# Cross attention: the last tile of keys holds 32 keys four times, and its four heads share one score product and one bank

## The chip, the cores and the metric

The kernel runs on one core of a Trainium2 chip. The metric is the device time of one execution in microseconds (us). Five engines matter: TensorE (PE; its weight loads are listed as PEld), VectorE (DVE), ScalarE (ACT), GpSimd (POOL) and SyncE (SP), which issues the DMAs.

## The reference

A two-layer decoder over x of 1024 rows by 128 and a context of 6404 rows by 128. The change touches layer 0's cross attention, with 16 heads of width 8. Cut to what matters:

```python
q = larope(heads(layernorm(x) @ Wq + bq))        # 16 heads, 1024 x 8
k, v = heads((ctx @ Wkv + bkv))                  # 16 heads, 6404 x 8; k is rotated too
scores = q @ k.T * scale, masked by mask_BxS2    # 1024 x 6404 for each head
out = softmax(scores) @ v                        # then @ Wo + bo, added to x
```

## The kernel before

The program runs six stages one after another, with a barrier of all engines between them: linear attention, this cross attention, a mixture of 8 experts, an LSTM step, a latent attention and a mixture of 32 experts.

The cross attention has four blocks. `context_keys` (lines 264 to 515) loads the context in 17 groups of three tiles of 128 rows, projects keys and values, rotates the keys and lays them out as `key_rows`: for each group g of four heads a 128-row array, in which head h owns rows 32h to 32h+31 (`ROW` = 32), and one column per key. SP issues the loads in a fixed order: weights, tables, two loads of mask bytes (lines 323 and 324), then the rows (lines 329 to 332). TensorE waits for all of `s_load` before its first product. 6404 keys are 50 tiles of 128 and 4 keys more, so the 51st tile is loaded from row 6276 on: it holds 124 keys that tile 50 had already, whose mask is put to zero by `fresh` (line 460), and 4 new ones.

A second block makes the queries, and `attend` (lines 636 to 836) is the loop. Ahead of it VectorE waits for `head_rows` (a 0/1 table of which row belongs to which head), packs the queries of each group, TensorE turns them, and VectorE keeps them as `query_rows`.

The loop is unrolled and its order is written out in the code. There are 8 passes (4 groups of heads by 2 halves of 512 queries). A pass has 51 tiles by 4 heads = 204 slots. A slot is one score product: 128 keys by 512 queries of one head, from 32 rows, into one bank of PSUM (line 693). Three slots are a unit, 68 in a pass and 544 in all. ScalarE does a unit's exponential in one instruction of 128 x 1536 (line 767). The scores use banks 0 to 2 and 3 to 5 in turn, so the products of unit u wait for the exponential of unit u-2. TensorE's step for unit u is: its three score products, then the weighing (line 702) of each tile whose last slot lies in unit u-2. To weigh a tile is four products, one for each head, each adding value columns times exponentials to that head's 32 rows of bank 6 or 7; each shows as two instructions in the trace. At the 50th tile of a pass `open_sums` zeroes the next pass's bank (line 711), and at the fourth tile of the next pass `turn_sums` turns the sums (line 717) that VectorE copied (line 826):

```python
for u in range(NU + 2):
    if u < NU:
        scores(u)
    ...
    for tile in range(NTILES):
        if (tile * G0 + G0 - 1) // WIDE == u - 2:
            ...
            weigh(tile)
```

The last block projects the result and adds it to x.

Of the kernel before, what the change touches and what calls it, by code (L numbers as in the profile page):

```python
# [263 lines left out]
def context_keys(nc, kept, ps, a, stack):  # L264
# [10 lines left out]
    with ExitStack() as own:  # L275
# [39 lines left out]
        with nc.Block() as block:  # L315
            @block.sync
            def _(sp):
                mask_rows = a["mask_BxS2_bf1"][0]
                sp.dma_start(w_kv[:, :], a["L0_xattn_Wkv"]).then_inc(s_load, 16)
                sp.dma_start(rope[:, :, :, :], a["rope_k"]).then_inc(s_load, 16)  # L320
                sp.dma_start(b_kv[:, :], spread(a["L0_xattn_bkv"])).then_inc(s_load, 16)
                sp.dma_start(fresh[:, :], a["fresh"]).then_inc(s_load, 16)
                sp.dma_start(mask_u8[:, 0:NK - 1], mask_rows[0:(NK - 1) * P].rearrange("(t p) -> p t", p=P)).then_inc(s_load, 16)
                sp.dma_start(mask_u8[:, NK - 1:NK], columns(mask_rows[LAST:LC])).then_inc(s_load, 16)
                for j in range(NI):
                    if j >= 2:
                        sp.wait_ge(s_turn, j - 1)
                    if j < NI - 1:
                        sp.dma_start(rows[j % 2][:, :, :], ctx[j * U0 * P:(j + 1) * U0 * P, :].rearrange("(t p) c -> p t c", p=P)).then_inc(s_rows[j % 2], 16)
                    else:  # L330
                        sp.dma_start(rows[0][:, 0:U0 - 1, :], ctx[j * U0 * P:(NK - 1) * P, :].rearrange("(t p) c -> p t c", p=P)).then_inc(s_rows[0], 16)
                        sp.dma_start(rows[0][:, U0 - 1, :], ctx[LAST:LC, :]).then_inc(s_rows[0], 16)
                sp.wait_ge(s_load, 6 * 16)

            @block.tensor
            def _(pe):
                def turn_rows(j, k):
                    for n in range(U0):
                        last = nc.tensor.transpose(ps[:, 0, n * P:(n + 1) * P], rows[k][:, n, :], ident[:, :])
                    last.then_inc(s_turn, 1)  # L340

                def project(j):
                    if later(j, 1):
                        pe.wait_ge(s_kv_kept, j)
                    pe.wait_ge(s_turned, j + 1)
                    for n in range(U0):
                        last = nc.tensor.matmul(ps[:, 1 + n, 0:2 * P], turned[:, n, :], w_kv[:, :], start=True, stop=True)
                    last.then_inc(s_kv, 1)

                def turn_keys(j, k):  # L350

                    pe.wait_ge(s_second, j + 1)
                    pe.wait_ge(s_low, j + 1)
                    pe.wait_ge(s_packed, j + 1)
                    for n in range(U0):
                        if later(j, 1):
                            pe.wait_ge(s_keys_kept, j * U0 + (n - U0 + 1))
                        for g in range(NG):
                            last = nc.tensor.matmul(ps[:, 4 + n, g * P:(g + 1) * P],
                                                    packed[k][:, n, g * G0:(g + 1) * G0, :].rearrange("p h r -> p (h r)"),  # L360
                                                    unit[:, :], start=True, stop=True)
                        last.then_inc(s_keys, 1)

                def each(j, k):
                    project(j)
                    if isinstance(j, int):
                        if j + 1 < NI:
                            pe.wait_ge(s_rows[1 - k], 16 * ((j + 1) // 2 + 1 + (j + 1 == NI - 1)))
                            turn_rows(j + 1, 1 - k)
                    else:  # L370
                        pe.wait_ge(s_rows[1 - k], (j + (1 + k)) * 8 + 8)
                        turn_rows(j + 1, 1 - k)
                    if later(j, 2):
                        turn_keys(j - 2, k)

                pe.wait_ge(s_load, 6 * 16)
                pe.wait_ge(s_rows[0], 16)
                turn_rows(0, 0)
                steps(pe, each)
                turn_keys(NI - 2, 1)  # L380
                turn_keys(NI - 1, 0)
# [67 lines left out]
            def _(dve):  # L449
# [5 lines left out]
                    step(nc.vector.tensor_copy(flat, turned[:, 0, 0:1].to_broadcast([P, U0 * NG * G0 * ROW])), s_ones)  # L455
                    step(nc.vector.tensor_scalar(packed[k][:, :, :, 3 * D0:3 * D0 + 2], packed[k][:, :, :, 3 * D0:3 * D0 + 2].bitcast(F32), 1.0, None, ALU.add), s_ones)
                step(nc.vector.memset(best[:, :, :], 0.0), s_ones)
                dve.wait_ge(s_load, 6 * 16)
                step(nc.vector.tensor_copy(mask[:, :], mask_u8[:, :]), s_mask)
                step(nc.vector.tensor_scalar(mask[:, NK - 1:NK], mask[:, NK - 1:NK], fresh[:, 0:1], None, ALU.mult), s_mask)  # L460
                step(nc.vector.tensor_scalar(mask_bias[:, :], mask[:, :], -MASKED, MASKED, ALU.mult, ALU.add), s_mask)
# [174 lines left out]
def attend(nc, kept, ps, a, scaled, guard, attended, flag):  # L636

    key_rows, values, ident = kept["key_rows"], kept["values"], kept["ident"]  # L640
    WIDE = 3
    UNITS = NK * G0 // WIDE
    RING = 6
    NPASS = 2 * NG
    NU, NTILES = NPASS * UNITS, NPASS * NK

    def slot(c):

        return c // (NK * G0), c // G0 % NK, c % G0

    with ExitStack() as own:
        m = Memory(nc, own, "loop")
        head_rows = m.sb("head_rows", [P, G0])
        query_rows = m.sb("query_rows", [P, NG, T], F32R)
        key_tile = [m.sb(f"key_tile{n}", [P, G0, P], F32R) for n in range(2)]
        exps = m.sb("exps", [P, RING, WIDE, HALF])
        packed = exps[:, 0:2, :, :].rearrange("p u w c -> p (u w c)")[:, 0:T].rearrange("p (t h r) -> p t h r", h=G0, r=ROW).bitcast(F32R)
        sums = [m.sb(f"sums{n}", [P, HALF]) for n in range(2)]
        inverse = m.sb("inverse", [P, NT // 2, G0])
        zero = m.sb("zero", [P, 1])  # L660
        row_max, chunk_max, new_guard = m.sb("row_max", [P, NT, G0]), m.sb("chunk_max", [P, NT, G0]), m.sb("new_guard", [P, NT, G0])
        s_load, s_set, s_constant, s_high, s_packed, s_turned, s_queries = (m.sem(n) for n in (
            "loaded", "set", "constant_rows", "high", "packed", "queries_turned", "queries"))
        s_score, s_exp, s_weighted = (m.sem(n) for n in ("scores", "exps", "weighted"))
        s_sums, s_back, s_inv, s_norm = (m.sem(n) for n in ("sums", "sums_turned", "inverse", "normalised"))
        x_alone, x_scores, x_max, x_pack, x_packed, x_turned, x_step = (m.sem(n) for n in (
# [10 lines left out]
        with nc.Block() as block:  # L677
# [6 lines left out]
            def _(pe):  # L684
                def scores(u):

                    if u >= 2:
                        pe.wait_ge(s_exp, u - 1)
                    for n in range(WIDE):
                        p, t, h = slot(WIDE * u + n)  # L690
                        g, b = divmod(p, 2)
                        rows = slice(h * ROW, (h + 1) * ROW)
                        last = nc.tensor.matmul(ps[:, WIDE * (u % 2) + n, :], key_rows[rows, g, t * P:(t + 1) * P],  # L693
                                                query_rows[rows, g, b * HALF:(b + 1) * HALF], start=True, stop=True)
                    last.then_inc(s_score, 1)

                def weigh(tile):
                    p, t = divmod(tile, NK)
                    g = p // 2
                    for h in range(G0):  # L700
                        c = tile * G0 + h
                        last = nc.tensor.matmul(ps[h * ROW:h * ROW + D0 + 1, 6 + p % 2, :], values[:, t, g * G0 + h, :],  # L702
                                                exps[:, c // WIDE % RING, c % WIDE, :], start=False, stop=t == NK - 1,
                                                skip_group_check=True)
                    last.then_inc(s_weighted, 1)
# [18 lines left out]
                with pe.Fori(0, NG) as g:  # L724
# [3 lines left out]
                    with pe.If(bits > SAFE_BITS):  # L728
# [10 lines left out]
                        pe.wait_ge(x_packed, g + 1)  # L739
                        turn_queries(x_turned)  # L740

                pe.wait_ge(s_queries, NG)
                open_sums(0)
                for u in range(NU + 2):
                    if u < NU:
# [2 lines left out]
                        pe.wait_ge(s_exp, u - 1)  # L748
                    for tile in range(NTILES):

                        if (tile * G0 + G0 - 1) // WIDE == u - 2:
                            p, t = divmod(tile, NK)
                            if t == 3 and p:
                                turn_sums(p - 1)
                            if t == NK - 2 and p + 1 < NPASS:
                                open_sums(p + 1)
                            weigh(tile)
# [3 lines left out]
            def _(act):  # L761
                for u in range(NU):
                    act.wait_ge(s_score, u + 1)
                    if u >= RING:

                        act.wait_ge(s_weighted, (WIDE * (u - RING) + WIDE - 1) // G0 + 1)
                    nc.scalar.activation(exps[:, u % RING, :, :], ps[:, WIDE * (u % 2):WIDE * (u % 2) + WIDE, :], ACT.Exp).then_inc(s_exp, 1)  # L767

            @block.vector
            def _(dve):  # L770
# [2 lines left out]
                step(nc.vector.memset(packed[:, :, :, 3 * D0 + 3:ROW].bitcast(F32), 0.0), s_constant)  # L773
                step(nc.vector.memset(packed[:, :, :, 3 * D0 + 2:3 * D0 + 3].bitcast(F32), 1.0), s_constant)
                dve.wait_ge(s_load, 16)
                bits = nc.vector.value_load(flag[0:1, 1:2].bitcast(I32))


# [1126 lines left out]
def shape_constants():  # L1905
# [11 lines left out]
    def picks(experts, hidden):  # L1917
# [3 lines left out]
        return ((rows == unit) | (rows == unit + 32)).astype(np.float32).reshape(P, -1, P)  # L1921

    p = np.arange(P)
    keys = np.stack([t * P + p if t < NK - 1 else LAST + p for t in range(NK)], axis=1)
    return {
        "ident": np.eye(P, dtype=np.float32),
        "tri": np.triu(np.ones((P, P), np.float32)),
        "rope_q": angles(np.stack([t * P + p for t in range(NT)], axis=1), T),
        "rope_k": angles(keys, LC),
        "fresh": (p >= REPEATED).astype(np.float32)[:, None].copy(),  # L1930
        "order8": before(8),
        "order4": before(4),
        "picks0": picks(8, 176),
# [34 lines left out]
```

## Time and profile before

| | us |
|---|---|
| three runs | 2797.97, 2807.65, 2794.25; median 2797.97 |
| the profiled execution's own time | 2795.86 |
| its span in the profile | 2794.0 |
| TensorE, ScalarE, VectorE busy | 2457.2, 1991.7, 1048.7 |
| the loop, start of its first and of its last exponential | 207.7, 944.5 |

Times within the profile count from the start of the span. Busy time of TensorE is modelled from pipelined products. In part 5 of the page "busy" is time in which at least one instruction of the group ran: where instructions overlap, the count times the mean is more.

### The profile page before, as it was taken

Reading aid. Unit: us, or ns where it says so; the run is one execution under the profiler, and the core shown is the slowest. Engines: PE = TensorE matmul, PEld = TensorE weight load, DVE = VectorE, ACT = ScalarE, POOL = GpSimd, SP = SyncE. Lnnn points to the kernel's source line nnn. Section 1 sums busy time; section 2 is a strip of 40 time slices with the busy share of each in tenths; the row PEclk is TensorE's granted clock in tenths of the full one; section 3 lists DMA queues with packets and bytes.
Section 4 is the critical chain, followed back from the end, with each engine's and each line's share of the span. In section 5 each row is a group of like instructions: output and inputs, shape, how many; then the busy total and the mean of one; then the engine's idle time right before and its main releaser. Section 6 shows DMA issues by size and latency. Waiting matters only on the chain. (4 is left out here: it accounts for less than half of the span.)

```text
span 2794.0 us, 33118 instructions
## 1 busy us (share of the span) xinstructions
PE 2457.2 (88%) x12882; PEld 1587.2 (57%) x12882; DVE 1048.7 (38%) x1569; ACT 1991.7 (71%) x1821; POOL 75.1 (3%) x85
## 2 busy tenths in 40 slices
PE   4848888888888793599999999998999999999979
PEld 3632222222222381278777777887777777778858
DVE  4850000000000256544454454444544545444454
ACT  1529999999999723478678576776786776777831
POOL 0510000000000001000000000000000000000000
PEclk8759999999999895699999999999999999999989
DMA  2100000000000102000000000000000000000010
GB/s 31 39 3 1 1 1 1 1 1 1 1 1 1 52 1 57 2 1 1 4 1 1 5 1 1 4 1 5 0 1 5 1 1 4 1 2 1 1 64 8
DMA packets 36631, 21.55 MB, mean 8 GB/s; under 512 B 14304, under 2 KB 33472, under 8 KB 36352
## 3 DMA queue, kind: packets, MB, share of 16 engines
q1 hardware_dynamic: 36480, 19.31, 2.7%
q8 instruction: 122, 2.00, 0.3%
q14 instruction: 29, 0.24, 0.0%
HBM read 18.78 MB, written 0.52 MB: 7 GB/s over the span
## 5 line engine op out<-in xcount | busy, mean ns | idle before, releaser
L1849 DVE TENSOR_TENSOR hed_exps_low<-hed_exps,hed_exps_high 128x1024 fp32r<-128x1024 f32 x472 | 587.0, 1244 | 775.5 <-ACT hed_exps_high L1667 775.3
L767 ACT ACTIVATE loop_exps<-ps 128x1536 f32<-128x1536 f32 x544 | 733.4, 1710 | 26.8 <-PE ps L693 26.8
L1662 ACT ACTIVATE hed_exps<-ps,hed_minus 128x1024 f32<-128x1024 f32 x472 | 527.5, 1117 | 214.0 <-PE ps L1530 213.8
L1667 ACT ACTIVATE hed_exps_high<-ps,hed_minus 128x1024 fp32r<-128x1024 f32 x472 | 527.8, 1118 | 117.9 <-PE ps L1543 117.1
L702 PE MATMUL ps<-loop_exps,ctx_values 128*9 128x512 f32 x3264 | 428.5, 597 | 0.3 <-ACT loop_exps L767 0.3
L1543 PE MATMUL ps<-hed_exps_high,lat_z_rows_high 128*128 128x512 f32 x944 | 372.4, 394 | 6.1 <-DVE hed_exps_low L1849 6.1
L1543 PE MATMUL ps<-hed_exps_low,lat_z_rows_high 128*128 128x512 f32 x944 | 376.3, 399 | 0.0
L1543 PE MATMUL ps<-hed_exps_high,lat_z_rows_low 128*128 128x512 f32 x944 | 374.4, 397 | 0.0
L693 PEld LDWEIGHTS ps<-loop_query_rows,ctx_key_rows 32*128 32x128 f32 x1632 | 102.8, 182 | 476.3 <-ACT loop_exps L767 460.0
L1530 PE MATMUL ps<-hed_r_media_high,lat_z_cols_high 128*128 128x512 f32 x816 | 339.4, 416 | 30.6 <-ACT hed_exps_high L1667 16.9
L693 PE MATMUL ps<-loop_query_rows,ctx_key_rows 32*128 32x512 f32 x1632 | 275.0, 498 | 81.7 <-ACT loop_exps L767 79.8
L1530 PE MATMUL ps<-hed_r_media_low,lat_z_cols_high 128*128 128x512 f32 x816 | 329.6, 404 | 7.6 <-issue 7.6
L1530 PE MATMUL ps<-hed_r_media_high,lat_z_cols_low 128*128 128x512 f32 x816 | 324.2, 397 | 0.0
L826 DVE COPY loop_sums<-ps 128x512 f32<-128x512 f32 x8 | 5.5, 692 | 689.1 <-PE ps L702 689.1
L1543 PEld LDWEIGHTS ps<-hed_exps_high,lat_z_rows_high 128*128 128x128 f32 x944 | 179.7, 190 | 53.9 <-DVE hed_exps_low L1849 8.7
L1543 PEld LDWEIGHTS ps<-hed_exps_low,lat_z_rows_high 128*128 128x128 f32 x944 | 178.6, 189 | 42.6
L1543 PEld LDWEIGHTS ps<-hed_exps_high,lat_z_rows_low 128*128 128x128 f32 x944 | 179.2, 190 | 39.8
L1530 PEld LDWEIGHTS ps<-hed_r_media_high,lat_z_cols_high 128*128 128x128 f32 x816 | 155.7, 191 | 78.6 <-ACT hed_exps_high L1667 21.7
L1530 PEld LDWEIGHTS ps<-hed_r_media_low,lat_z_cols_high 128*128 128x128 f32 x816 | 156.1, 191 | 46.6 <-issue 15.3
L1530 PEld LDWEIGHTS ps<-hed_r_media_high,lat_z_cols_low 128*128 128x128 f32 x816 | 155.7, 191 | 36.7
L702 PEld LDWEIGHTS ps<-loop_exps,ctx_values 128*9 128x9 f32 x3264 | 48.4, 88 | 105.2 <-issue 103.2
L1096 ACT ACTIVATE mix_silu<-ps 128x1024 f32<-128x1024 f32 (+1 forms) x31 | 31.9, 1028 | 83.9 <-PE ps L994 83.9
(332 smaller groups left out, 1939.6 us busy)
## 6 DMA issues: line engine op xcount, KB each, us to landing
ctxb_rows<-in_ctx SPq DMA_DIRECT2D x16, 192.0 KB, 2.4
mix_picks_in<-in_picks SPq DMA_DIRECT2D x1, 1024.0 KB, 9.9
mix_w_in<-in_mix_expert_gate SPq DMA_DIRECT2D x1, 768.0 KB, 5.9
mix_w_in<-in_mix_expert_up SPq DMA_DIRECT2D x1, 768.0 KB, 7.6
mix_w_in<-in_L_ffn_exp_gate SPq DMA_DIRECT2D x1, 704.0 KB, 4.8
mix_w_in<-in_L_ffn_exp_up SPq DMA_DIRECT2D x1, 704.0 KB, 6.4
mix_picks_in<-in_picks SPq DMA_DIRECT2D x1, 704.0 KB, 7.7
mix_w_down<-in_L_ffn_exp_down SPq DMA_DIRECT2D x1, 704.0 KB, 9.2
```

What stands on the lines that cost most here:

```text
L693: last = nc.tensor.matmul(ps[:, WIDE * (u % 2) + n, :], key_rows[rows, g, t * P:(t + 1) * P], query_rows[rows, g, b * HALF:(b + 1) * HALF] ...
L702: last = nc.tensor.matmul(ps[h * ROW:h * ROW + D0 + 1, 6 + p % 2, :], values[:, t, g * G0 + h, :], exps[:, c // WIDE % RING, c % WIDE, :], ...
L767: nc.scalar.activation(exps[:, u % RING, :, :], ps[:, WIDE * (u % 2):WIDE * (u % 2) + WIDE, :], ACT.Exp).then_inc(s_exp, 1)
L826: nc.vector.tensor_copy(sums[p % 2][:, :], ps[:, 6 + p % 2, :]).then_inc(s_sums, 1)
L1096: nc.scalar.activation(silu[i % 2][0:k, :], bank[0:k, 0:T], ACT.Silu).then_inc(s_silu, 1)
L1530: last = nc.tensor.matmul(ps[:, 2 * (t % 2) + c, :], z_cols[zp][:, t * P:(t + 1) * P], group[rp][:, c * HALF:(c + 1) * HALF], start=n == 0 ...
L1543: last = nc.tensor.matmul(ps[:, (4 if t < NM else 6) + c, :], z_rows[zp][:, t, :], e[t % 2][:, c * HALF:(c + 1) * HALF], start=t == first ...
L1662: nc.scalar.activation(exps[t % 2][:, :], pair, ACT.Exp, bias=minus[:, 0:1]).then_inc(s_exp, 1)
L1667: nc.scalar.activation(high[t % 2][:, :], pair, ACT.Exp, bias=minus[:, 0:1]).then_inc(s_high, 1)
L1849: nc.vector.tensor_tensor(low[t % 2][:, :], exps[t % 2][:, :], high[t % 2][:, :].bitcast(F32), ALU.subtract).then_inc(s_low, 1)
```

## The change

The last tile now holds the last 32 keys (rows 6372 to 6403) four times, once for each head of a group. The mask bytes and the rows of that tile are loaded by four DMAs of 32 partitions each instead of one of 128; `fresh_edge` masks all but the last 4 keys of every copy. Ahead of the loop VectorE makes `edge`: the last tile's key columns times `head_rows`, so that columns 32h to 32h+31 keep head h's rows alone; and it multiplies the last tile's values by the same table, so that head h weighs only its own copy. One product of all 128 rows then gives the scores of four heads in one bank, one slot instead of four. A pass has 201 slots, 67 units, and there are 536 units in all. All four weighing products of the last tile read that one slot. `slot_of` and `tile_of` map between tiles and slots. TensorE has one more wait, `s_edge`, ahead of the loop, and one in a branch that is taken only for a large bound of the scores.

```diff
-                sp.dma_start(fresh[:, :], a["fresh"]).then_inc(s_load, 16)
+                sp.dma_start(fresh[:, :], a["fresh_edge"]).then_inc(s_load, 16)
-                sp.dma_start(mask_u8[:, NK - 1:NK], columns(mask_rows[LAST:LC])).then_inc(s_load, 16)
+                for h in range(G0):
+                    sp.dma_start(mask_u8[h * ROW:(h + 1) * ROW, NK - 1:NK], columns(mask_rows[LC - ROW:LC], ROW)).then_inc(s_load, 16)
...
-                        sp.dma_start(rows[0][:, U0 - 1, :], ctx[LAST:LC, :]).then_inc(s_rows[0], 16)
-                sp.wait_ge(s_load, 6 * 16)
+                        for h in range(G0):
+                            sp.dma_start(rows[0][h * ROW:(h + 1) * ROW, U0 - 1, :], ctx[LC - ROW:LC, :]).then_inc(s_rows[0], 16)
+                sp.wait_ge(s_load, 9 * 16)
...
-    UNITS = NK * G0 // WIDE
+    SLOTS = (NK - 1) * G0 + 1
+    UNITS = SLOTS // WIDE
...
-        return c // (NK * G0), c // G0 % NK, c % G0
+        return c // SLOTS, c % SLOTS // G0, c % SLOTS % G0
+    def tile_of(c):
+        return c // SLOTS * NK + c % SLOTS // G0
+    def slot_of(tile, h):
+        return tile // NK * SLOTS + min(tile % NK * G0 + h, SLOTS - 1)
...
+                        if t == NK - 1:
+                            last = nc.tensor.matmul(ps[:, WIDE * (u % 2) + n, :], edge[:, g, :], query_rows[:, g, b * HALF:(b + 1) * HALF],
+                                                    start=True, stop=True)
+                            continue
...
-                        c = tile * G0 + h
+                        c = slot_of(tile, h)
...
+                        pe.wait_ge(x_step, (g + 1) * (NI + 3))
                 pe.wait_ge(s_queries, NG)
+                pe.wait_ge(s_edge, 2)
...
-                        if (tile * G0 + G0 - 1) // WIDE == u - 2:
+                        if slot_of(tile, G0 - 1) // WIDE == u - 2:
...
-                        act.wait_ge(s_weighted, (WIDE * (u - RING) + WIDE - 1) // G0 + 1)
+                        act.wait_ge(s_weighted, tile_of(WIDE * (u - RING) + WIDE - 1) + 1)
...
                 dve.wait_ge(s_load, 16)
+                nc.vector.tensor_tensor(edge[:, :, :].rearrange("p g (h c) -> p g h c", h=G0),
+                                        key_rows[:, :, (NK - 1) * P:NK * P].bitcast(F32).rearrange("p g (h c) -> p g h c", h=G0),
+                                        head_rows[:, :].unsqueeze(1).unsqueeze(3).to_broadcast([P, NG, G0, ROW]), ALU.mult).then_inc(s_edge, 1)
+                last_values = values[:, NK - 1, :, :].rearrange("p (g h) d -> p g h d", h=G0)
+                nc.vector.tensor_tensor(last_values, last_values, head_rows[:, :].unsqueeze(1).unsqueeze(3).to_broadcast([P, NG, G0, D0 + 1]),
+                                        ALU.mult).then_inc(s_edge, 1)
...
-    keys = np.stack([t * P + p if t < NK - 1 else LAST + p for t in range(NK)], axis=1)
+    keys = np.stack([t * P + p if t < NK - 1 else LC - ROW + p % ROW for t in range(NK)], axis=1)
+        "fresh_edge": (p % ROW >= ROW - (P - REPEATED)).astype(np.float32)[:, None].copy(),
```

## Rows read from the trace of the kernel before

**Rows 1.** The page: its first line, and TensorE's granted clock in 40 slices.
```profile
span 2794.0 us, 33118 instructions
...
PEclk8759999999999895699999999999999999999989
```

**Rows 2.** Stretches: length; PE, PEld, DVE, ACT, POOL busy (count); clock; DMA share; GB/s.
```profile
50.00:100.00 50.00, 32.36 (x142) 26.59 (x141) 33.97 (x68) 14.12 (x30) 17.67 (x27) 0.69 0.30 49
...
100.00:150.00 50.00, 39.65 (x207) 33.73 (x205) 45.26 (x90) 27.50 (x59) 25.87 (x40) 0.83 0.10 28
...
400.00:500.00 100.00, 89.16 (x675) 21.39 (x672) 1.79 (x5) 99.55 (x75) 0.00 (x0) 1.00 0.00 1
```

**Rows 3.** The same view, the first ten microseconds of the loop.
```profile
207.00:217.00 10.00, 8.33 (x38) 1.92 (x42) 0.00 (x0) 7.41 (x6) 0.00 (x0) 0.50 0.00 0
```

**Rows 4.** Part 5 of the page: the loop's exponentials.
```profile
L767 ACT ACTIVATE loop_exps<-ps 128x1536 f32<-128x1536 f32 x544 | 733.4, 1710 | 26.8 <-PE ps L693 26.8
```

**Rows 5.** Line 767 alone: count, nanoseconds min/median/max, first and last start.
```profile
L767 ACT ACTIVATE loop_exps<-ps x544: 1444/1744/1917, 207.7 to 944.5; 128x1536 f32<-128x1536 f32 x182
```

**Rows 6.** Timeline of ACT in pass 0: start, length, work, count [idle before].
```profile
207.73 5.48 ACT L767 ACTIVATE loop_exps<-ps 128x1536 f32<-128x1536 f32 x4 [21.53 <-PE ps L693]
...
218.19 22.94 ACT L767 ACTIVATE loop_exps<-ps 128x1536 f32<-128x1536 f32 x17 [0.21 <-PE ps L693]
```

**Rows 7.** Timeline of ACT over the passes: pass 1 from its second unit on.
```profile
303.36 91.67 ACT L767 ACTIVATE loop_exps<-ps 128x1536 f32<-128x1536 f32 x68 [0.44 <-PE ps L693]
```

**Rows 8.** Timeline in the middle of a pass.
```profile
602.90 0.50 PE L693 MATMUL ps<-loop_query_rows,ctx_key_rows 32*128 32x512 f32 x3 [0.64 <-ACT loop_exps L767]
...
603.33 1.05 PE L702 MATMUL ps<-loop_exps,ctx_values 128*9 128x512 f32 x8
...
604.31 0.51 PE L693 MATMUL ps<-loop_query_rows,ctx_key_rows 32*128 32x512 f32 x3
```

**Rows 9.** Timeline of ACT, its last four units before a pass boundary's stall.
```profile
296.98 5.94 ACT L767 ACTIVATE loop_exps<-ps 128x1536 f32<-128x1536 f32 x4
```

**Rows 10.** Timeline of TensorE at the same boundary.
```profile
300.36 0.50 PE L693 MATMUL ps<-loop_query_rows,ctx_key_rows 32*128 32x512 f32 x3
...
300.78 1.13 PE L711 MATMUL ps<-loop_zero,ident 128*128 128x512 f32 x2
...
301.84 1.04 PE L702 MATMUL ps<-loop_exps,ctx_values 128*9 128x512 f32 x8
...
302.82 0.50 PE L693 MATMUL ps<-loop_query_rows,ctx_key_rows 32*128 32x512 f32 x3
```

**Rows 11.** Timeline at the end of the last pass.
```profile
944.14 1.95 PE L702 MATMUL ps<-loop_exps,ctx_values 128*9 128x512 f32 x16
...
946.40 1.05 PE L702 MATMUL ps<-loop_exps,ctx_values 128*9 128x512 f32 x8 [0.30 <-ACT loop_exps L767]
```

**Rows 12.** Timeline of TensorE in a later stage: two whole-array products in a row.
```profile
1323.77 0.39 PE L1530 MATMUL ps<-hed_r_media_high,lat_z_cols_high 128*128 128x512 f32 x1
...
1324.00 0.40 PE L1530 MATMUL ps<-hed_r_media_low,lat_z_cols_high 128*128 128x512 f32 x1
```

**Rows 13.** Timeline: VectorE's multiplications and the head of the attend block.
```profile
175.86 2.50 DVE L578 TENSOR_TENSOR qry_part<-qry_q,qry_rope 128x512 f32<-128x512 f32 x4
...
183.50 0.29 DVE L586 TENSOR_TENSOR att_guard<-att_guard,ctx_key_bound 128x128 f32<-128x128 f32 x1 [0.45 <-ACT att_guard L552]
...
187.37 0.29 DVE L783 CAST loop_exps<-att_scaled 128x256 fp32r x1 [1.86 <-DMA loop_head_rows<-in_head_rows]
```

**Rows 14.** Timeline: the keys stage starts.
```profile
55.37 4.00 SPq L324 DMA_DIRECT2D ctxb_mask_u<-in_mask_BxS_bf  x1
...
63.30 0.88 PE L339 MATMUL ps<-ident,ctxb_rows 128*128 128x128 f32 x3 [11.81 <-DMA ctxb_rows<-in_ctx]
```

**Rows 15.** Timeline of the queue SP at the last tile.
```profile
132.77 0.47 SPq L332 DMA_DIRECT2D ctxb_rows<-in_ctx  x1
```

**Rows 16.** Timeline of TensorE: the last three row tiles are turned.
```profile
142.79 0.85 PE L339 MATMUL ps<-ident,ctxb_rows 128*128 128x128 f32 x3
```

More of the change, by code:

```diff
@@ L367, in each @@
                         if j + 1 < NI:
-                            pe.wait_ge(s_rows[1 - k], 16 * ((j + 1) // 2 + 1 + (j + 1 == NI - 1)))
+                            pe.wait_ge(s_rows[1 - k], 16 * ((j + 1) // 2 + 1 + G0 * (j + 1 == NI - 1)))
                             turn_rows(j + 1, 1 - k)
@@ L374, in each @@
                         turn_keys(j - 2, k)
-                pe.wait_ge(s_load, 6 * 16)
+                pe.wait_ge(s_load, 9 * 16)
                 pe.wait_ge(s_rows[0], 16)
@@ L457, in _ @@
                 step(nc.vector.memset(best[:, :, :], 0.0), s_ones)
-                dve.wait_ge(s_load, 6 * 16)
+                dve.wait_ge(s_load, 9 * 16)
                 step(nc.vector.tensor_copy(mask[:, :], mask_u8[:, :]), s_mask)
@@ L655, in attend @@
         key_tile = [m.sb(f"key_tile{n}", [P, G0, P], F32R) for n in range(2)]
+        edge = m.sb("edge", [P, NG, P], F32R)
         exps = m.sb("exps", [P, RING, WIDE, HALF])
@@ L661, in attend @@
         row_max, chunk_max, new_guard = m.sb("row_max", [P, NT, G0]), m.sb("chunk_max", [P, NT, G0]), m.sb("new_guard", [P, NT, G0])
-        s_load, s_set, s_constant, s_high, s_packed, s_turned, s_queries = (m.sem(n) for n in (
-            "loaded", "set", "constant_rows", "high", "packed", "queries_turned", "queries"))
+        s_load, s_set, s_constant, s_high, s_packed, s_turned, s_queries, s_edge = (m.sem(n) for n in (
+            "loaded", "set", "constant_rows", "high", "packed", "queries_turned", "queries", "edge"))
         s_score, s_exp, s_weighted = (m.sem(n) for n in ("scores", "exps", "weighted"))
```

## The prediction

> **What bounds the kernel now.** I read the page first: a span of 2794.0 us and a granted clock that stands at nine tenths or more in slices 4 to 13, where the loop lies, and is lower in the two or three before [rows 1]. The change touches two places, the keys stage (about 53 to 162 us) and the attend loop (207 to 947 us), so the next view is the busy time by stretches. In 400:500 ScalarE is busy for 99.55 us of 100 and TensorE for 89.16, at the full clock [rows 2]: the exponentials bound the loop, with TensorE close behind. The page's group says the same: ScalarE waited 26.8 us in all ahead of 544 exponentials [rows 4], 21.5 of it before the first [rows 6]; that leaves little to win by TensorE alone.
>
> The third view is the timeline of ScalarE. Early in pass 0, 17 exponentials take 22.94 us [rows 6]. An exponential lasts 1.44 us at the least and 1.91 at the most [rows 5], and it is longer the longer ScalarE has run without a stall. With a first of 1.45 and a last of about 1.65 us the starts lie (22.94 - 1.65) / 16 = 1.331 us apart and the ends (22.94 - 1.45) / 16 = 1.343. I read this as an output rate of 1.343 us for a unit, with starts that may run ahead of it by up to 1.91 - 1.45 = 0.46 us. That lead is a cushion: an exponential that starts up to 0.46 us late still ends in time. A pass from stall to stall is 91.67 + 0.44 = 92.11 us [rows 7], against 68 x 1.343 = 91.3.
>
> The fourth view is the same timeline for TensorE in the middle of a pass: scores to scores is 604.31 - 602.90 = 1.41 us where a tile is weighed between them, and one step of four has no tile and begins after 0.64 us of idleness [rows 8]. Three steps at 1.41 put TensorE 3 x (1.41 - 1.343) = 0.2 us behind, and the fourth makes it up. TensorE has no room for one tile more in a step.
>
> The fifth is the pass boundary, and it decides this case. The four units before it start at 296.98 and end at 302.92, the next starts at 303.36 [rows 9, 7]. TensorE shows why: scores at 300.36, `open_sums` 1.06, a tile 0.98, next scores only at 302.82 [rows 10], 2.46 us on instead of 1.34. The unit that waits ends at 303.36 + 1.45 = 304.81 where the output rate would have had 302.92 + 1.34 = 304.26: 0.55 us are lost there. So the cushion is used up, and whatever is added to that step is paid in full.
>
> **The change part by part.**
>
> *One unit fewer in each pass.* 8 x 1.343 = 10.7 us of ScalarE's time go. The 24 score products that go (1632 to 1608) are worth nothing by themselves, since TensorE doesn't bound the loop.
>
> *Where the last tile is weighed.* This is the price. Before, the 50th tile ends in slot 199, unit 66 of the pass, and the 51st in slot 203, unit 67; each has a step of its own. Now they end in slots 199 and 200, both in unit 66. So one step holds `open_sums` and eight products (16 instructions) instead of four. Two tiles in a row took 1.95 us at the end of the last pass [rows 11], 0.975 each. The step of 2.46 us becomes 3.44. Since the cushion is gone by then, ScalarE's stall grows by 0.975, from 0.44 us to about 1.4. In the last pass there is no `open_sums`, but the two tiles stand behind the last exponential, where one stood before (946.40, 1.05 us [rows 11]): again 0.975. Together 8 x 0.975 = 7.8 us back. The step after it, which held the 51st tile, is now empty; nobody waits for TensorE there, so that returns nothing (at most 0.07 a pass, the 1.41 over 1.343).
>
> *The four weighing products of the last tile* read one bank of exponentials instead of four, the same number of columns: no cost. If they no longer ran side by side, the step would be longer; no row shows such a case, the nearest is 0.975, which I take, and in the range I allow it half again (0.5 x 8 = 4 us). ScalarE's wait for a free buffer (`tile_of`, six units back) stays behind work done two steps earlier: nothing.
>
> *The edge product.* It is the third product of unit 66, takes all 128 rows, and can't run beside the two 32-row products ahead of it. Whole-array products of 512 columns follow one another at 1324.00 - 1323.77 = 0.23 us and last 0.39 [rows 12]. Unit 66 is the third after tiles, at the end of TensorE's falling behind, so its exponential starts late by all of it: 0.23 to 0.5 us. The cushion of 0.46 (unit 65 starts at 296.98 and ends at 302.92 - 3 x 1.343 = 298.89 [rows 9]; unit 66 is due to end at 300.23, and with a start at 296.98 + 1.34 + 0.43 it ends at 300.20) takes it: 0, at most 0.49 x 8 = 3.9 us if it takes none.
>
> A rule speaks against this edit. What the rows show: from a group of score products to other work is 0.42 to 0.43 us (300.36 to 300.78, 602.90 to 603.33 [rows 8, 10]), about twice the 0.23 between products of one kind [rows 12]. The Trainium skill, "TensorEngine Tiling (Array Packing)", section "Tiling Modes", says that a change of the tiling mode drains the engine. The trace agrees so far as 0.43 is near the 0.50 of a whole score group. By the rule the edge product costs 0.43 to 0.5 and stands at the edge of the cushion, the sum growing by up to 0.04 x 8 = 0.3 us; by the rate of like products it costs 0.23 and nothing shows.
>
> *VectorE ahead of the queries.* Two multiplications now stand between the wait for `head_rows` and the first cast at 187.37 [rows 13], and everything up to the loop hangs on that cast. `edge` is 128 x 512: four of that size took 2.50 us, 0.63 to 0.69 each. The values are 128 x 144: a 128 x 128 one took 0.29, so 0.33. Together +1.0 us on the path (0.6 to 1.4). The wait on `s_edge` stands after the queries and never holds. The wait in the branch isn't reached: no instruction of the branch is in the trace.
>
> *The DMAs.* Three more loads of mask bytes are issued ahead of the first rows. SP takes 4.00 us for line 324, behind the 6400 single bytes of line 323 [rows 14]; the three others at 0.47 us each [rows 15] make +1.4 if the first rows go out later by all of it and land later too. But those rows, issued at about 55.37 + 4.00 = 59.4, were there only for the first product at 63.30 [rows 14], as they queue behind the bytes, and part of the delay falls into that wait. Between 0 and 1.4; I take 0.7, the middle. The three more row loads of the last tile add 1.4 us from 132.77 on [rows 15] and are wanted at 142.79 [rows 16]: hidden by two groups' work, with more than 5 us to spare.
>
> *Sum.* -10.7 + 7.8 + 0 + 1.0 + 0.7 = -1.2 us. The profiled execution took 2795.86 (span 2794.0), so 2794.7 by its own time; it is 2.1 us below the median of the runs. From the median 2797.97 I forecast 2796.8.
>
> **The rivals.**
>
> A. *The boundary stall doesn't grow.* Then the units are pure gain: -10.7 + 1.7 = -9.0, 2789.0 us. For it: ScalarE is busy 99.55 of 100, and a unit fewer is a unit fewer. Against it: TensorE works without a gap from 300.36 to 302.82 and ScalarE already waits 0.44 there.
>
> B. *The edge product isn't covered.* TensorE stops between the 32-row products and the one of 128 rows, and the exponential is paid as late as it starts: 0.49 us at each of 8 places, +3.9, so 2796.8 + 3.9 = 2800.7. It ends above the old time once it costs over 1.2 / 8 = 0.15 us a pass. Against it: a cushion of 0.46 us at just this place [rows 5, 9]. The Trainium skill's rule on tiling modes, above, is what would bring it about.
>
> C. *The keys stage falls to the lower clock for longer.* The clock there changes between 1.2 and 2.4 GHz: mean 0.69 in 50:100 and 0.83 in 100:150, with TensorE busy 39.65 us in the latter [rows 2]. The first products come up to 1.4 us later, and the pattern of levels can fall otherwise. At 0.69 in both stretches 39.65 x (0.83 / 0.69 - 1) = +8.0 us: 2804.8. It outweighs the gain from a mean of 0.805 on. The same can go the other way. Where the loop starts, the clock is at 0.50 for 10 us more [rows 3]; a shift by 1.7 us is worth under 1 us either way there.
>
> That the change doesn't do what it says can't well be: the unit count is written out in the code.
>
> **How the numbers follow.** The forecast gets 0.60, A 0.12, B 0.10, C 0.13, anything else 0.05. The forecast's own range is 2794 to 2800 (the DMAs' and VectorE's bounds, run to run). The range of 2787 to 2805 takes in A, B and C and the bound on the weighing products. Half a per cent, 14 us, is about what a measurement of this kernel can tell from no change (its three runs spread over 13 us). None of the cases reaches it: faster 0.06, same 0.87, slower 0.07, the ends from sums of two cases or a luckier or unluckier clock.
>
> **What would show it.** 536 exponentials; a stall near 1.4 us in each pass, at the second unit of the next one; a pass of 92.11 - 1.343 + 0.975 = 91.7 us; 16 weighing instructions in a row behind `open_sums`; exponentials that start late at unit 66 and no loss at their ends; the loop's first exponential about 1.7 us after 207.73 [rows 6]. Wrong would be a pass of 90.8 (A), of 92.2 (B), or the stretch 63 to 160 us longer by more than 2 us (C).

## The result and the profile after

| | kernel before | changed kernel |
|---|---|---|
| median of the runs, us | 2800.59 (6 runs, 2794.25 to 2807.94) | 2783.85 (6 runs, 2780.18 to 2785.75) |
| span of the profiled execution | 2794.0 | 2778.4 |
| first exponential of the loop | 207.73 | 207.32 |
| VectorE copies the last pass's sums | 947.51 | 941.56 |
| first and last weighing with `z_rows_high` in the latent attention | 1182.4, 2659.8 | 1179.5, 2644.1 |

The ratio of the runs is 0.9935 (95% interval 0.9921 to 0.9949): 16.7 us less by the medians, 15.6 by the two spans. I had forecast 1.2 us less. The table splits the 15.6: 0.4 us were gained before the loop, 5.5 in the loop (739.8 us became 734.2), 3.0 were lost between the loop and the first of the latent weighings, 12.8 were gained in the latent attention (1477.4 became 1464.6), which the change doesn't touch, and 0.1 lost after it. This is one execution of each kernel, 2795.86 and 2780.18 us long, so the parts of a few us hold for this pair only.

The 3.0 us between the loop and the latent attention go with the clock and not with the kernel. By the clock records in the traces TensorE was there at its lower level, 1.2 GHz, for 133.1 us before and 143.4 after. In five of the ten profiles of this document it was there for at most 133.1 us, and the stretch took 234.9 to 236.1; in the other five for at least 136.5, and it took 237.9 to 238.8. Kernels with the loop of before and with the changed one stand in both groups.

The exponentials and the latent attention's products on the page of the changed kernel, the columns as before; the first line answers to [rows 4].

```profile
L786 ACT ACTIVATE loop_exps<-ps 128x1536 f32<-128x1536 f32 x536 | 722.2, 1704 | 31.6 <-PE ps L709 31.5
...
L1555 PE MATMUL ps<-hed_r_media_low,lat_z_cols_high 128*128 128x512 f32 x816 | 327.7, 402 | 0.0
```

ScalarE's timeline over the passes, answering to [rows 7]: a pass is now 90.26 + 1.31 = 91.57 us, with a wait of 1.31 in it where 0.44 was. The wait stands ahead of the third unit of a pass and not of the second, as I had said: the stall still comes 69 exponentials after the loop's start, but a pass has 67.

```profile
302.54 90.26 ACT L786 ACTIVATE loop_exps<-ps 128x1536 f32<-128x1536 f32 x67 [1.30 <-PE ps L709]
394.11 90.25 ACT L786 ACTIVATE loop_exps<-ps 128x1536 f32<-128x1536 f32 x67 [1.31 <-PE ps L709]
```

TensorE at the boundary, answering to [rows 10], with the edge product:

```profile
296.11 0.50 PE L709 MATMUL ps<-loop_query_rows,ctx_key_rows 32*128 32x512 f32 x2
...
296.54 0.50 PE L705 MATMUL ps<-loop_query_rows,loop_edge 128*128 128x512 f32 x1
...
298.67 0.50 PE L709 MATMUL ps<-loop_query_rows,ctx_key_rows 32*128 32x512 f32 x3
...
299.10 1.13 PE L727 MATMUL ps<-loop_zero,ident 128*128 128x512 f32 x2
...
300.16 1.91 PE L718 MATMUL ps<-loop_exps,ctx_values 128*9 128x512 f32 x16
...
301.99 0.73 PE L709 MATMUL ps<-loop_query_rows,ctx_key_rows 32*128 32x512 f32 x6
```

The step lasts 301.99 - 298.67 = 3.32 us (forecast 3.44), with sixteen weighing instructions in a row. The edge product starts 0.43 us after the start of the two of 32 rows. ScalarE shows what that costs, in units 65 and 66:

```profile
295.30 1.91 ACT L786 ACTIVATE loop_exps<-ps 128x1536 f32<-128x1536 f32 x1
```
```profile
297.08 1.47 ACT L786 ACTIVATE loop_exps<-ps 128x1536 f32<-128x1536 f32 x1
```

Unit 65 ends at 297.21. Unit 66 starts 297.08 - 295.30 = 1.78 us after unit 65 starts, instead of 1.33, and ends at 298.55, which is 297.21 + 1.34: no loss.

The surprise is in the latent attention. TensorE's code there is a loop over six of the eight heads. These are TensorE's products where it jumps back, in the kernel before and in the changed one:

```profile
1728.25 0.47 PE L1530 MATMUL ps<-hed_r_media_high,lat_z_cols_high 128*128 128x512 f32 x1 [2.13 <-issue]
1728.56 0.39 PE L1530 MATMUL ps<-hed_r_media_low,lat_z_cols_high 128*128 128x512 f32 x1
1728.79 0.40 PE L1530 MATMUL ps<-hed_r_media_high,lat_z_cols_low 128*128 128x512 f32 x1
1729.02 0.57 PE L1530 MATMUL ps<-hed_r_media_high,lat_z_cols_high 128*128 128x512 f32 x1
1730.97 0.80 PE L1530 MATMUL ps<-hed_r_media_low,lat_z_cols_high 128*128 128x512 f32 x1 [1.38 <-issue]
1731.57 0.63 PE L1530 MATMUL ps<-hed_r_media_high,lat_z_cols_low 128*128 128x512 f32 x1
```
```profile
1720.46 0.47 PE L1555 MATMUL ps<-hed_r_media_high,lat_z_cols_high 128*128 128x512 f32 x1 [2.39 <-issue]
1720.77 0.39 PE L1555 MATMUL ps<-hed_r_media_low,lat_z_cols_high 128*128 128x512 f32 x1
1721.00 0.40 PE L1555 MATMUL ps<-hed_r_media_high,lat_z_cols_low 128*128 128x512 f32 x1
1721.24 0.39 PE L1555 MATMUL ps<-hed_r_media_high,lat_z_cols_high 128*128 128x512 f32 x1
1721.47 0.39 PE L1555 MATMUL ps<-hed_r_media_low,lat_z_cols_high 128*128 128x512 f32 x1
```

Both stand still at the jump. The kernel before stands still again after four products, and from there its products last 0.63 instead of 0.39 us: the granted clock has fallen to its lower level. "issue" means that no other engine is waited for. The waits of that stretch (waiting line, releaser, us in all, times, longest), first before, then after:

```profile
PE ps L1530 <- issue: 19.0, 10, 2.6
```
```profile
PE ps L1555 <- issue: 11.4, 5, 2.5
```

And ten microseconds around the same jump, before and after (the first window opens 0.9 us after the standstill began, the second with it): the granted clock (behind the brackets) is a mix of its two levels, 1.2 and 2.4 GHz, in the one and full in the other.

```profile
1727.00:1737.00 10.00, 7.38 (x20) 5.49 (x21) 1.19 (x2) 2.46 (x3) 0.00 (x0) 0.66 0.01 2
```
```profile
1718.00:1728.00 10.00, 7.61 (x33) 5.92 (x33) 4.38 (x4) 4.51 (x5) 0.88 (x1) 1.00 0.01 3
```

Twenty products in ten microseconds against 33. At the five jumps such windows have mean clocks of 0.67, 0.66, 0.83, 0.66 and 0.66 before, and 0.83, 1.00, 0.83, 1.00 and 1.00 after. The page has code arriving on a queue of its own (q8: 122 packets and 2.00 MB in the kernel before, so about 16 KB each). These are its transfers in 20 us around that jump, in slices of 0.5 us, from 1720 us on in the kernel before and from 1708 on in the changed one:

```profile
GB/s 0 0 0 0 0 0 0 0 0 0 0 33 0 0 0 0 0 33 0 0 0 0 0 0 0 0 0 0 0 0 0 0 0 0 0 0 33 0 0 0
```
```profile
GB/s 0 0 0 0 0 0 0 0 0 0 0 0 0 0 0 0 0 0 33 0 0 0 0 0 0 33 0 0 0 0 0 0 0 0 0 0 0 0 0 33
```

In both a piece moves at the jump (1725.6 and 1717.5) and the next some 3 us later (1728.6 and 1720.9). TensorE goes on 2.7 and 3.0 us after the first piece. In the kernel before it stops again after four products and goes on at 1730.97, 2.3 us after the second piece; in the changed one it works on without a stop.

What the change did to this stage is to its place in memory: TensorE's program has 24 products less ahead of it, which are 48 instructions, and two instructions more for the wait in the branch, so 46 less. My theory: where the head loop begins within such a piece of code decides whether a second piece must be waited for right after the jump. The rivals: the later stages gained because they started earlier, or by the clock's luck.

### The profile page after: what moved, and what is told of

It is laid out like the page before. It is cut to its first block and busy times, and to the rows that moved or that the text cites. A ratio compares the mean times of both kernels' runs of the same rounds, so it can differ in the third digit from the quotient of the medians.

```text
span 2778.4 us, 33063 instructions
## 1 busy us (share of the span) xinstructions
PE 2449.2 (88%) x12858; PEld 1585.0 (57%) x12858; DVE 1051.9 (38%) x1571; ACT 1978.9 (71%) x1813; POOL 79.3 (3%) x85
## 5 line engine op out<-in xcount | busy, mean ns | idle before, releaser
L1874 DVE TENSOR_TENSOR hed_exps_low<-hed_exps,hed_exps_high 128x1024 fp32r<-128x1024 f32 x472 | 580.3, 1229 | 760.6 <-ACT hed_exps_high L1692 760.3
L786 ACT ACTIVATE loop_exps<-ps 128x1536 f32<-128x1536 f32 x536 | 722.2, 1704 | 31.6 <-PE ps L709 31.5
L709 PE MATMUL ps<-loop_query_rows,ctx_key_rows 32*128 32x512 f32 x1600 | 268.9, 497 | 79.5 <-ACT loop_exps L786 78.4
L1555 PEld LDWEIGHTS ps<-hed_r_media_high,lat_z_cols_high 128*128 128x128 f32 x816 | 155.1, 190 | 85.7 <-ACT hed_exps_high L1692 29.2
```

The source lines that it names most:

```text
L1555: last = nc.tensor.matmul(ps[:, 2 * (t % 2) + c, :], z_cols[zp][:, t * P:(t + 1) * P], group[rp][:, c * HALF:(c + 1) * HALF], start=n == 0 ...
L1874: nc.vector.tensor_tensor(low[t % 2][:, :], exps[t % 2][:, :], high[t % 2][:, :].bitcast(F32), ALU.subtract).then_inc(s_low, 1)
```

## The experiments

**Moving the code alone, in the kernel before.**

```diff
                 open_sums(0)
+                for n in range(8):
+                    nc.tensor.matmul(ps[0:1, 0, 0:1], ident[:, 0:1], zero[:, :], start=True, stop=True)
                 for u in range(NU + 2):
```

> The kernel before with eight products of one column by one column added ahead of the attend loop: 32 more instructions in TensorE's program, about 1 us of work, and nothing else. Theory 1 (placement of code): in the latent attention TensorE's loop over the heads jumps back, and in the kernel before it stands still twice there, 2.1 to 2.5 us at the jump and 2 us again four products later, since a second piece of code must be fetched. The changed kernel has some 46 instructions less ahead of that loop and shows the first standstill only. Moving the loop's start by 32 instructions the other way puts it past the end of the piece: the second standstill goes, the latent stage shrinks from 1601.8 to about 1591, and the whole is 8 to 11 us faster than the kernel before (ratio 0.996). Theory 2 (the later stages gained because they started earlier, or by the luck of the clock): a latent stage of 1600 to 1603 us, a ratio of 1.000 to 1.001.

Measured: 2791.1 us (5 runs) against 2801.04, ratio 0.9967 (0.9954 to 0.998): 9.9 us faster with more work in it. The waits for code:

```profile
PE ps L1532 <- issue: 11.1, 5, 2.6
```

Five instead of ten, as in the changed kernel. The latent attention shrank less than expected in the profiled execution: 1470.4 us between the first and the last weighing, against 1477.4. TensorE was at its lower clock level for 41.0 us of it, as long as in the kernel before, so these 7.0 us go to the waits (19.0 against 11.1 in all). Theory 2 is out: nothing starts earlier here, no other work is changed, and the interval of the ratio ends below 1.

**Moving it back, in the changed kernel** (the same, `range(11)`).

> The changed kernel with eleven such one-column products ahead of the attend loop: 44 more instructions, so that the head loop of the latent attention stands again, within about two instructions, where it stood in the kernel before. Theory 1: the second standstill, 2 us some four products after the jump, is back at five jumps, the latent stage takes about 1601 us instead of 1591.8, and the ratio to the kernel before is 0.997 instead of 0.9935: what is left is the cross attention's 5.9 us and little else. Theory 2: the latent stage stays at 1591 to 1593 us and the ratio at 0.993 to 0.994.

Measured: 2799.22 us (12 runs), ratio 0.9993 (0.9982 to 1.0004). The waits are back, and so is the time; the latent attention took 1483.8 us, more than in the kernel before.

```profile
PE ps L1557 <- issue: 20.0, 11, 2.6
```

The time came back by more than the expected 10 us: 15 of the 16.7. The second standstill comes after four products again. The cross attention's gain is still in the trace (passes of 91.57), but the total is only 1.8 us under that of the kernel before; its interval reaches from 5 us less to 1 us more. The latent stage is longer by 6 us than that of the kernel before. In it TensorE was at the lower clock level for 51.2 us instead of 41.0. This profiled execution took 2806.01 us where the twelve have a median of 2799.22, so it isn't typical of the twelve.

**A whole piece of code** (`range(64)`, 256 instructions, in the changed kernel).

> The changed kernel with 64 one-column products ahead of the attend loop: 256 instructions, which is the number that fits the 16 KB pieces in which the trace shows code arriving (64 bytes each). Theory 1a (what counts is where the head loop starts within a piece): the position is the same as in the changed kernel, so the latent attention waits at 5 places for code, 11 to 12 us in all, and takes 1590 to 1592 us; the total is the changed kernel's plus 2 to 4 us for the products themselves, ratio to the kernel before 0.994 to 0.995. Theory 1b (any displacement, or more code, brings the time back, as 44 instructions did): 10 waits or more, ratio 0.998 to 1.001.

Measured: 2786.2 us (5 runs), ratio 0.9958 (0.9945 to 0.9972), and

```profile
PE ps L1557 <- issue: 10.9, 5, 2.3
```

So 44 instructions bring the standstills back and 256, which I had reckoned as one whole piece, do not: it is the place within a piece, not the amount of code. The latent attention took 1468.3 us. Over all ten profiles its length sorts by that one count. With ten or eleven waits: 1477.4, 1480.3, 1483.6, 1483.8 us. With five: 1464.6, 1468.3, 1468.5, 1469.2, 1470.4, 1470.4. The means differ by 12.7 us, of which the waits themselves are 7.5. The rest goes with the clock: TensorE was at the lower level for 41 to 55 us of the stage in the first four and for 24 to 41 in the other six. Two pairs take the parts apart. The kernel before and the first padded one have 41.0 us each at the lower level and differ by the waits, 7.0 us. The padded one and the changed kernel have the same waits (11.1 and 11.4) but 41.0 and 23.9 us at the lower level, and differ by 5.8 us. That the second standstills bring the low clock about is likely, since it falls right behind them, but not shown: the changed kernel's clock fell at two of its five jumps without one, and its execution was lucky in this.

**The edge product over 32 rows.**

```diff
-edge[:, g, :], query_rows[:, g, b * HALF:(b + 1) * HALF],
+edge[0:ROW, g, :], query_rows[0:ROW, g, b * HALF:(b + 1) * HALF],
```

> The changed kernel, with the edge product taken over the first 32 rows instead of all 128, so that it runs beside the two ahead of it (the scores of three heads are left out of the last tile). If the cushion covers the edge product, as forecast, a pass stays at 91.57 us within 0.05. If it is paid (rival B), a pass shrinks by 0.2 to 0.5 us, 1.6 to 4 us in all.

Measured: 2782.89 us in one run, and on ScalarE's timeline a pass of 90.25 + 1.31 = 91.56 us, as in the changed kernel:

```profile
397.66 90.25 ACT L786 ACTIVATE loop_exps<-ps 128x1536 f32<-128x1536 f32 x67 [1.31 <-PE ps L709]
```

In this trace the edge product starts together with the two ahead of it (all at 299.66), and its exponential starts 1.37 us after the one before instead of 1.78. The pass is no shorter for that: in the changed kernel the cushion takes the edge product whole. Rival B is out.

**The set-up alone, in the kernel before** (the four-piece loads, and VectorE's two multiplications into buffers that nobody reads).

```diff
-                sp.dma_start(mask_u8[:, NK - 1:NK], columns(mask_rows[LAST:LC])).then_inc(s_load, 16)
+                for h in range(G0):
+                    sp.dma_start(mask_u8[h * ROW:(h + 1) * ROW, NK - 1:NK], columns(mask_rows[LAST + h * ROW:LAST + (h + 1) * ROW], ROW)).then_inc(s_load, 16)
...
+                nc.vector.tensor_tensor(edge[:, :, :].rearrange("p g (h c) -> p g h c", h=G0),
...
+                nc.vector.tensor_tensor(edge_values[:, :, :, :], values[:, NK - 1, :, :].rearrange("p (g h) d -> p g h d", h=G0),
...
                 bits = nc.vector.value_load(flag[0:1, 1:2].bitcast(I32))
```

> The kernel before with the set-up of the change alone: the last tile's mask bytes and rows loaded in four pieces each (the same keys as before), and VectorE's two multiplications by the table, whose results nobody reads. As forecast: first product of the keys stage 0.7 us later (0 to 1.4), first cast of the queries 1.0 us later after the issue of the table's load. What the changed kernel's trace suggests: 0.3 us later at the first product, and 0.0 to 0.1 at the cast (2.51 us from the load's issue against 2.47), since what was 1.86 us of waiting for the table is in part VectorE's read of the bound, which now runs beside the multiplications. Total within 3 us of the kernel before.

Measured: 2803.29 us in one run, against 2801.04. In the trace of the kernel before, then in its own and in that of the changed kernel:

```profile
184.90 0.33 SPq L680 DMA_DIRECT2D loop_head_rows<-in_head_rows  x1
```
```profile
185.64 0.33 SPq L684 DMA_DIRECT2D loop_head_rows<-in_head_rows  x1
...
187.45 0.69 DVE L780 TENSOR_TENSOR loop_edge<-ctx_key_rows,loop_head_rows 128x512 fp32r<-128x512 f32 x1 [1.19 <-DMA loop_head_rows<-in_head_rows]
188.06 0.30 DVE L783 TENSOR_TENSOR loop_edge_values<-ctx_values,loop_head_rows 128x144 f32<-128x144 f32 x1
188.31 0.29 DVE L792 CAST loop_exps<-att_scaled 128x256 fp32r x1
```
```profile
184.44 0.33 SPq L692 DMA_DIRECT2D loop_head_rows<-in_head_rows  x1
...
186.09 0.69 DVE L795 TENSOR_TENSOR loop_edge<-ctx_key_rows,loop_head_rows 128x512 fp32r<-128x512 f32 x1 [1.04 <-DMA loop_head_rows<-in_head_rows]
186.70 0.30 DVE L799 TENSOR_TENSOR ctx_values<-ctx_values,loop_head_rows 128x144 f32<-128x144 f32 x1
186.95 0.29 DVE L808 CAST loop_exps<-att_scaled 128x256 fp32r x1
```

From the load's issue to the cast it is 2.67 and 2.51 us, where the kernel before took 187.37 [rows 13] - 184.90 = 2.47. The multiplications have the sizes of the forecast (0.69 and 0.30) and cost 0.04 to 0.2. The first cast of the kernel before didn't wait for the table all of its 1.86 us: here the first multiplication starts 0.86 us ahead of the cast, so the table was there. In between lies the read of the bound (`value_load`). The traces hold a record of it, 0.55 us long: it starts at 186.57 in the kernel before, ahead of the cast, and at 186.15 in the changed kernel, beside the multiplication of 186.09.

The first product of the keys stage must be counted from the stage's first load, since the stage itself starts between 52.9 and 54.9 us in the ten profiles. From there it came after 10.20 us before, 10.38 here and 10.41 in the changed kernel: 0.2 us later, against 0.7. But three traces with the old loads have 9.95 to 10.20 and the seven with the new ones 10.32 to 10.90, 0.5 us more by their means.

**Weighing the last tile one step later.**

```diff
-                        if slot_of(tile, G0 - 1) // WIDE == u - 2:
+                        if slot_of(tile, G0 - 1) // WIDE + (tile % NK == NK - 1 and tile + 1 < NTILES) == u - 2:
```

> The changed kernel, but the last tile of a pass is weighed one step later, in the step that has no tile, so that no step holds two (the last pass stays as it is). If the second tile in the step is what the boundary costs, the wait of 1.3 us falls back to 0.45 and a pass takes 67 x 1.343 + 0.78 = 90.8 us instead of 91.57, 5.4 us less over seven boundaries: about 2778.5 us, ratio to the kernel before 0.992. If the wait has another cause (the edge product, the turn of the sums), a pass stays at 91.5.

Measured: a wait of 0.45 us and a pass of 90.91 us from start to start, 2780.87 us in all (5 runs), ratio 0.9935 (0.9922 to 0.9949).

```profile
395.49 90.47 ACT L786 ACTIVATE loop_exps<-ps 128x1536 f32<-128x1536 f32 x67 [0.45 <-PE ps L709]
```

So the second tile in the step is what the wait grew by. The gain of 0.66 us a pass, 4.6 in all, is under what the totals can tell: 3 us less than the changed kernel, at the same ratio.

**Opening the sums in a step without a tile as well**, on top of the split.

```diff
-                            if t == NK - 2 and p + 1 < NPASS:
-                                open_sums(p + 1)
...
+                    if (u - 2) % UNITS == UNITS - 3 and (u - 2) // UNITS + 1 < NPASS:
+                        open_sums((u - 2) // UNITS + 1)
```

> As the one before, and the next pass's sums are opened in the step without a tile three units before the pass ends, instead of ahead of its 50th tile. TensorE then has no step longer than 1.5 us and the cushion of 0.46 us covers it: a pass of 67 x 1.343 = 90.0 us with no wait of ScalarE at the boundary, 10.9 us less than the changed kernel over seven boundaries, about 2773 us, ratio to the kernel before 0.990. If the cushion is smaller than read, a wait of 0.2 to 0.5 us stays and a pass takes 90.3 to 90.6 us.

Measured: 2778.02 us (5 runs), ratio 0.9914 (0.9898 to 0.993), the fastest version here. ScalarE doesn't wait any more:

```profile
299.83 600.87 ACT L786 ACTIVATE loop_exps<-ps 128x1536 f32<-128x1536 f32 x445
```

445 exponentials without a gap, but at 600.87 / 445 = 1.350 us and not 1.343: a pass of 67 is 90.5. The opening now stands in the same step as the edge product and both draw on one cushion. The exponential of that unit is down to 1.48 us, so the cushion is empty, and five of the next seven units take TensorE's 1.41 us. The loop, to VectorE's copy of the last sums, lasts 934.97 - 208.72 = 726.25 us against 734.24, 8.0 less where 10.9 were expected, and the total has 5.8 of it. In the profiles the latent attention gave 5.8 us back (1470.4 against 1464.6), with 37.5 us at the lower clock level against 23.9.

**Opening the sums in a tile-less step, in the kernel before.**

```diff
+                    if (u - 2) % UNITS == UNITS - 4 and (u - 2) // UNITS + 1 < NPASS:
+                        open_sums((u - 2) // UNITS + 1)
...
-                            if t == NK - 2 and p + 1 < NPASS:
-                                open_sums(p + 1)
```

> The kernel before with the next pass's sums opened in the step without a tile, four units before the pass ends. If the opening is the whole of what the boundary cost there, a pass takes 68 x 1.343 = 91.35 us instead of 92.11 and ScalarE's wait of 0.45 us at the boundary is gone; if the wait has another cause it stays at 92.1.

Measured: 2797.98 us in one run, and no wait of ScalarE at any boundary:

```profile
298.96 601.82 ACT L767 ACTIVATE loop_exps<-ps 128x1536 f32<-128x1536 f32 x447
```

601.82 / 447 = 1.346 us each, so 68 of them take 91.6 us where a pass took 92.11. The loop lasts 940.90 - 206.71 = 734.2 us, as in the changed kernel: the opening was what the boundary cost in the kernel before. So the edit of this section gains as much in the loop as the whole change does, with one product moved. Its total stays near that of the kernel before (2799.57 in the same measurement), with ten waits for code and 54.6 us of the latent attention at the lower clock level.

## Why the prediction was wrong

- *Which stages to cost.* This is the step that failed. The sum held only what the change touches in the keys stage and the loop, and the stages behind were taken as they were. The term for them was nothing, without a reason given. The latent attention lost five standstills for code, 7.6 us of waiting, because TensorE's program ahead of it is 46 instructions shorter, and with them time at the low clock: 12.8 us in the profiles. Moving the code alone moves the time either way, by 10 us in the kernel before and 15 in the changed one. The trace of before showed the standstills as waits on "issue", and I did not look there.
- *One unit fewer*, 1.343 us each, and *the cushion of 0.46 us*: right. The edge product took the exponential's length from 1.91 to 1.47 us, that is 0.44 of the 0.46, and nothing was lost.
- *Where the last tile is weighed*: right in kind, a little too dear. The second tile of a step took 3.32 - 2.46 = 0.86 us and not 0.975, and the empty step behind returned the 0.07 that I had set aside. A pass came out at 91.57 against the 91.74 of the forecast, and 92.11 before. *The four weighing products of one bank* cost nothing.
- *The edge product*: right, 0 us. By the Trainium skill ("TensorEngine Tiling (Array Packing)", "Tiling Modes") a change of the tiling mode drains the engine. The 0.43 us between the two kinds of product fit that, as does their common start once the edge product has 32 rows, and none of it reaches the time.
- *VectorE ahead of the queries*: forecast +1.0, measured +0.04 to +0.2. The idle time before the first cast was put down to the table's load alone; 0.55 us of it was VectorE's read of the bound, beside which most of the new work fits.
- *The DMAs*: forecast +0.7, measured +0.2 in the two pairs and +0.5 over ten traces, inside its bounds. The row loads of the last tile were hidden: TensorE waited for rows only once, ahead of the stage's first product.
- *Rival C* named the clock of the keys stage. It didn't come about: from that stage's first load to the loop's first exponential the mean granted clock is 0.67 in both kernels, and the stretch took 154.6 and 154.1 us. Without the padded kernels it lies between 153.8 and 155.1 in every trace, so the set-up's few tenths are lost in the spread. The clock rose sooner in the loop: its first ten microseconds had a mean of 0.66 against 0.50 [rows 3]. The first stretch, of 69 units in both kernels, should have grown by 0.86 with its longer stall and shrank by 0.4. That is luck and no merit of the change: with some 9 us at the lower level in the loop, the loop of before takes 739.8 to 740.0 us in three traces, and the changed one 735.4 (with the edge product over 32 rows) and 735.7 (with 256 instructions ahead), 4.3 less.
- *What the change is worth by itself.* By the traces it is some 4 us: 4.3 in the loop, less the set-up's few tenths. The totals fit that, with an uncertainty as large: with the second standstills in both kernels the changed one is 2.4 us ahead (2799.22 less the padding's 0.6, against 2801.04), without them in either 6.8 (2783.85 against 2791.1 less 0.5). The padding's own time is read between the first cast and the first exponential, which take 20.4 us without it and 20.8 and 21.0 with eight and eleven products. The forecast's 1.2 was some 3 us too small; the rest of the 16.7 us is the place of the code and a clock that was kinder with it, and no term of mine was on either.

## What to carry to other kernels

An edit that changes how many instructions an engine has shifts all code behind it. Where a later stage jumps back in a long loop, look at that loop's waits on "issue" before and after, and pad the program by a few cheap instructions to tell the edit's gain from the code's place. Compare the time at the lower clock level in the stages as well: between two traces with the same waits it made 6 us here. A unit less of the bounding engine is worth its time only if the work that it covered finds another step: see to which steps the other engine's tasks fall, and count the lead as a cushion that is spent once.

## What the runs showed of the hardware that I had not expected

- At a backward jump over a long loop body TensorE stood still for 2.1 to 2.7 us. At all fifty such jumps of the ten traces a 16 KB piece of code moved at the jump, TensorE went on 2.7 to 3.3 us after it, and the next piece moved 3.0 to 3.6 us after the first.
- In four of the ten traces it stood still once more, about 1.5 us in the mean, four products behind the jump, and went on 2.2 to 2.9 us after the second piece. 32 more instructions ahead of the loop ended this in the kernel before; in the changed kernel 44 brought it and 256 didn't.
- The time between the start of two exponentials of 128 x 1536 was 1.331 us and between their ends 1.343. The lead built up over some 35 units and hid a start up to 0.44 us late.
- VectorE started 0.99 us of multiplications 0.06 us ahead of a `value_load` of 0.55 us, and the cast behind both came only 0.04 to 0.2 us later than without them.
